# Six shared places for the operands of three products, key and value weights in two loads, and new instruction orders

**Profile.** How to read it: one execution, slowest core, us unless ns; L and a number is a source line. 1 busy time by engine, 2 the same in 40 slices (tenths; PEclk the granted TensorE clock), 3 DMA queues, 4 the chain that set the end, 5 groups by cost and what they waited for, 6 DMA issues and landing times.

```text
span 240.8 us, 5138 instructions
## 1 busy us (share of the span) xinstructions
PE 229.6 (95%) x1726; PEld 170.2 (71%) x1726; DVE 180.4 (75%) x461; ACT 128.2 (53%) x281; POOL 133.1 (55%) x213
## 2 busy tenths in 40 slices
PE   7799969999999899999999999999999999999993
PEld 7696558887868567758758756757667757668881
DVE  6469796646889959588789699988679888755453
ACT  2777978744534552464294555733734464733430
POOL 5246989998898742704847816452814125416520
PEclk9999999999999999999999999999999999999999
DMA  6999997011000000000000000000000200102002
GB/s 190 394 419 374 283 408 262 3 44 44 3 1 3 0 3 0 0 4 0 0 4 1 3 3 0 0 3 1 0 4 0 90 0 4 42 0 91 16 29 87
DMA packets 6649, 16.93 MB, mean 70 GB/s; under 512 B 992, under 2 KB 992, under 8 KB 5856
## 3 DMA queue, kind: packets, MB, share of 16 engines
q1 hardware_dynamic: 6336, 16.60, 19.0%
q10 hardware_dynamic: 288, 0.01, 0.1%
HBM read 14.51 MB, written 2.10 MB: 69 GB/s over the span
## 4 chain that ended last, share of the span: by engine, by line
PE 81%; DVE 8%; DMA 5%; issue 3%; SPq 1%; DVEq 0%
PE bank L1481 42%; PE bank L1472 8%; PE bank L1591 6%; PE bank L1621 5%; PE bank L1542 5%; PE bank L1608 5%; PE bank L1635 3%; PE bank L1529 3%; DMA X<-in_x 3%; DMA wkv<-in_wkv 2%; PE bank L1535 2%; DVE NMHL L1114 2%; PE bank L1613 1%; PE bank L1497 1%; DVE H L1009 1%
## 5 line engine op out<-in xcount | busy, mean ns | idle before, releaser
L1114 DVE TENSOR_REDUCE NMHL<-bank 128x4 f32<-128x512 f32 x64 | 40.2, 682 | 5.3 <-PE bank L1591 5.1
L673 ACT ACTIVATE PT<-bank 128x512 f32<-128x512 f32 x64 | 33.6, 602 | 18.4 <-PE bank L1613 18.3
L605 ACT ACTIVATE XN<-X,shift,rstd 128x512 f32<-128x512 f32 x32 | 25.9, 816 | 11.5 <-POOL shift L392 9.1
L403 POOL TENSOR_TENSOR X<-X,gbias 128x512 f32<-128x512 f32 x16 | 21.6, 1351 | 11.8 <-ACT XN L605 11.8
L1064 DVE SCALAR_TENSOR_TENSOR X<-bank,small,X 128x512 f32<-128x512 f32 x24 | 17.9, 744 | 12.5 <-PE bank L1481 12.5
L1043 DVE BATCH_NORM_STATS2 stats<-X 128x6 f32<-128x512 f32 x32 | 22.0, 687 | 4.2 <-DMA X<-in_x 3.8
L1481 PE MATMUL bank<-w_s,H 128*128 128x512 f32 x96 | 24.6, 404 | 0.0
L1481 PE MATMUL bank<-wo_s,HC 128*128 128x512 f32 x96 | 24.5, 403 | 0.0
L1481 PE MATMUL bank<-wq_s,H 128*128 128x512 f32 x96 | 24.1, 400 | 0.0
L352 POOL TENSOR_TENSOR HC<-UT,HC 128x512 fp32r<-128x512 f32 x8 | 10.3, 1284 | 21.8 <-ACT HC L541 21.8
L1481 PEld LDWEIGHTS bank<-wo_s,HC 128*128 128x128 f32 x96 | 17.6, 189 | 4.9 <-issue 1.1
(11 more groups left out here) (146 smaller groups left out, 470.0 us busy)
## 6 DMA issues: line engine op xcount, KB each, us to landing
X<-in_x SPq DMA_DIRECT2D x8, 256.0 KB, 8.5
ct<-in_ctx_t SPq DMA_DIRECT2D x8, 256.0 KB, 6.7
C<-in_ctx SPq DMA_DIRECT2D x8, 256.0 KB, 6.5
out<-X SPq DMA_DIRECT2D x8, 256.0 KB, 2.0
PT<-in_lora_a SPq DMA_DIRECT2D x1, 1024.0 KB, 8.8
w_raw<-in_w SPq DMA_DIRECT2D x1, 1024.0 KB, 10.9
PT<-in_lora_b SPq DMA_DIRECT2D x1, 1024.0 KB, 12.9
wq_raw<-in_wq SPq DMA_DIRECT2D x1, 1024.0 KB, 15.2
```

What stands on the lines that cost most here:

```text
L403: pool.tensor_tensor(X[:, s], X[:, s], gbias[:, layer // 2], ALU.add).then_inc(on["xb_ready" if layer == 1 else "xb3_ready"], 1)
L605: act.activation(XN[:, n % XNBUF], X[:, s], ACT.Identity, bias=shift[:, layer, s], scale=rstd[:, layer, s]).then_inc(xn_ready[layer], 1)
L673: act.activation(PT[:, 2 * (n % TILES) + n // TILES], bank_of(f"S2_{s}_{n}")[:], ACT.Exp).then_inc(on["exp1_done"], 1)
L1114: dve.tensor_reduce(NMHL[:, s % 2, gp, 0].rearrange("p (g r) -> p r g", g=2)[:, 2 * m:2 * m + 2], bank_of(f"S1_{s}_{n}")[:].rearrange("p ( ...
```

**Starting point.**

- median of three runs: 242.25 us
- the profiled execution, its own time: 242.61 us
- its span in the trace: 240.8 us
- TensorE matmul busy: 229.6 us (95%)
- VectorE busy: 180.4 us (75%)
- ScalarE busy: 128.2 us (53%)
- GpSimd busy: 133.1 us (55%)
- HBM read, written: 14.51 MB, 2.10 MB
- granted TensorE clock, mean: 0.999

**Task.**

```python
x = x + tanh(g_xattn[0]) * cross_attention0(ctx, ctx, layernorm(x))     # over features
x = x + tanh(g_ffn[0])   * lora_linear(layernorm(x), gate, kernel, A, B, A_shared, B_shared)
x = x + tanh(g_xattn[1]) * cross_attention1(layernorm(x), ctx, ctx, positions, Wq, Wk, Wv, Wo)
                           # 32 heads of 16, 8 key heads, rotary positions, softmax
x = x + tanh(g_ffn[1])   * moe_linear(layernorm(x), W_base, b_base, W_gate, W_thr, b_thr, A, B)
                           # base product, 8 experts of rank 16, gates less a threshold
```

**Patch.** Three pairs of places become one ring of six, handed out in the order of a new list; the key and value weights come in two halves behind the second x; thirty warm-up transposes become twenty-six; and the order of steps is new on TensorE, VectorE, ScalarE and GpSimd, with the order of bank uses. The steps themselves are the same. The rest of the sync engine's order stays.

```diff
-QBUF, H2BUF, HCBUF, H3BUF = 2, 2, 2, 2
+QBUF, HTBUF = 2, 6
...
+HT_ORDER = """
+XT2_0 XT2_1 XT2_2 XT2_3 XT2_4 CN_0 XT2_5 CN_1 XT3_0 XT2_6 XT3_1 CN_2 XT2_7 CN_3 XT3_2 CN_4 XT3_3 CN_5 XT3_4 CN_6 XT3_5
+CN_7
+""".split()
+HT_PRODUCT = {"XT2": "Q", "CN": "WO", "XT3": "BASE"}
...
-        H2 = sb("H2", [H2BUF, 2, KC, P], F32R)
-        HC = sb("HC", [HCBUF, 2, KC, P], F32R)
-        H3 = sb("H3", [H3BUF, 2, KC, P], F32R)
+        HT = sb("HT", [HTBUF, 2, KC, P], F32R)
...
+        def ht_frame(stage, s):
+            return HT[:, HT_ORDER.index(f"{stage}_{s}") % HTBUF]
+
+        def ht_before(stage, s):
+
+            n = HT_ORDER.index(f"{stage}_{s}") - HTBUF
+            if n < 0:
+                return None
+            before_stage, before_s = HT_ORDER[n].split("_")
+            return filled_at(f"{HT_PRODUCT[before_stage]}_{before_s}")
...
             load_x(0)
             load_context_turned(0)
-            sp.dma_start(wkv[:], wkv_in).then_inc(on["w_kv_in"], 16)
+            load_x(1)
+            sp.dma_start(wkv[:, 0:2], wkv_in[:, 0:2]).then_inc(on["w_kv_in0"], 16)
+            sp.dma_start(wkv[:, 2:4], wkv_in[:, 2:4]).then_inc(on["w_kv_in1"], 16)
             load_context_turned(1)
             load_context(0)
-            load_x(1)
...
             def outputs_hi(s):
                 act.wait_ge(on["ot_ready"], s + 1)
-                if s >= HCBUF:
-                    act.wait_ge(*filled_at(f"WO_{s - HCBUF}"))
-                copy(HC[:, s % HCBUF, 0], OT).then_inc(on["oh_ready"], 1)
+                if ht_before("CN", s):
+                    act.wait_ge(*ht_before("CN", s))
+                copy(ht_frame("CN", s)[:, 0], OT).then_inc(on["oh_ready"], 1)
...
             def keys_values(s):
                 pe.wait_ge(ctx_t_in[s % TBUF], 16 * (s // TBUF + 1))
-                pe.wait_ge(on["w_kv_in"], 16)
                 bank = take(f"KV_{s}")
                 for c in range(KC):
+                    if not s and c % 2 == 0:
+                        pe.wait_ge(on[f"w_kv_in{c // 2}"], 16)
                     mm = pe.matmul(bank[:, 0:2 * P], ct[:, s % TBUF, c], wkv[:, c], start=(c == 0), stop=(c == KC - 1))
...
-            warm_up(30)
+            warm_up(26)
```

More of the change, by code:

```diff
@@ L483, in _ @@
[L483 to L486, removed]
+            wq_low(1)
+            ln_scale(0, 4)
+            wq_low(2)
+            k_add(3)
+            bias_by_gate(0)
+            ln_scale(1, 1)
+            add_bias(1, 0)
+            add_bias(1, 1)
+            w0_low(3)
+            ln_scale(1, 2)
+            wo_low(0)
+            wo_low(1)
+            ln_scale(1, 3)
+            ln_scale(0, 5)
+            add_bias(1, 2)
@@ new lines, in _ @@
+            ln_scale(0, 6)
+            ln_scale(0, 7)
+            ln_scale(2, 0)
+            wo_low(2)
+            ln_scale(2, 1)
+            wq_low(3)
+            ln_scale(1, 4)
+            add_bias(1, 3)
+            w_base_low(0)
+            w_base_low(1)
+            rotate_queries(0)
+            w_base_low(2)
+            add_bias(1, 4)
+            ln_scale(2, 2)
+            w_base_low(3)
+            ln_scale(1, 5)
+            rotate_queries(1)
+            ln_scale(1, 6)
+            wo_low(3)
@@ L487, in _ @@
+            add_bias(1, 5)
+            add_bias(1, 6)
+            ln_scale(2, 3)
+            rotate_queries(2)
+            bias_by_gate(1)
+            ln_scale(2, 4)
+            ln_scale(2, 5)
             k_add(4)
-            add_bias(1, 6)
             outputs_lo(0)
             rotate_queries(3)
-            ln_scale(2, 4)
+            ln_scale(1, 7)
+            add_bias(1, 7)
             k_add(5)
-            add_bias(1, 7)
+            ln_scale(3, 0)
+            rotate_queries(4)
@@ L722, in _ @@
[L722 to L727, removed]
+            wq_high(3)
+            exp0(1)
+            beff_high(1)
+            hi_of_transposed("XT1", 0)
+            xt0_copy(2)
+            normalize(0, 3)
+            value_heads(3)
+            xt0_copy(3)
+            exp0(2)
+            normalize(0, 4)
             normalize(1, 1)
-            xt0_copy(3)
-            beff_high(1)
+            exp0(3)
@@ L746, in _ @@
             w_base_high(3)
-            normalize(0, 4)
+            normalize(1, 2)
+            experts_b_high()
+            wo_high(3)
             hi_of_transposed("XT1", 2)
-            xt0_copy(4)
+            normalize(0, 5)
+            exp0(4)
             normalize(1, 3)
-            normalize(0, 5)
+            xt0_copy(5)
+            hi_of_transposed("XT1", 3)
             normalize(2, 0)
-            hi_of_transposed("XT1", 3)
+            normalize(0, 6)
             hi_of_transposed("XT2", 0)
-            xt0_copy(5)
@@ L789, in _ @@
             probabilities(0, 6)
+            probabilities(0, 7)
+            normalize(2, 4)
+            hi_of_transposed("XT2", 4)
             queries_hi(2)
             key_blocks(2)
-            probabilities(0, 7)
-            normalize(1, 6)
+            hi_of_transposed("XT1", 6)
+            normalize(2, 5)
             outputs_hi(0)
+            hi_of_transposed("XT2", 5)
+            value_heads(5)
             queries_copy(3)
-            value_heads(5)
             probabilities(1, 0)
@@ L825, in _ @@
             probabilities(2, 7)
-            normalize(2, 5)
             expert_rows(0)
+            queries_hi(4)
             hi_of_transposed("XT3", 0)
-            hi_of_transposed("XT2", 5)
-            queries_hi(4)
+            hi_of_transposed("XT2", 6)
             key_blocks(4)
             normalize(3, 1)
+            experts_to_sbuf(0)
+            value_heads(6)
+            gate_exponentials(0)
+            queries_copy(5)
+            expert_rows(1)
+            hi_of_transposed("XT3", 1)
             outputs_hi(2)
-            queries_copy(5)
-            normalize(2, 6)
+            hi_of_experts(0)
+            value_heads(7)
             probabilities(3, 0)
@@ L863, in _ @@
             probabilities(4, 7)
-            hi_of_experts(0)
+            hi_of_experts(1)
+            key_blocks(6)
             queries_hi(6)
+            normalize(3, 3)
+            queries_copy(7)
             outputs_hi(4)
-            queries_copy(7)
-            experts_to_sbuf(1)
             probabilities(5, 0)
             probabilities(5, 1)
-            gate_exponentials(1)
+            experts_to_sbuf(2)
             probabilities(5, 2)
             probabilities(5, 3)
+            expert_rows(3)
+            hi_of_transposed("XT3", 3)
+            gate_exponentials(2)
+            key_blocks(7)
             probabilities(5, 4)
@@ L1202, in _ @@
             w0_add(2)
+            residual(0, 0)
+            w0_add(3)
             aeff_low(2)
-            w0_add(3)
-            residual(0, 0)
             ln_moments(1, 0)
+            ln_moments(0, 3)
+            beff_low(0)
             aeff_low(3)
+            k_products(3)
+            max0(1)
+            ln_moments(0, 4)
+            probabilities0(1)
+            beff_low(1)
+            lo_of_transposed("XT1", 0)
             residual(0, 1)
             max0(2)
-            ln_moments(0, 3)
+            ln_moments(1, 1)
             probabilities0(2)
-            ln_moments(1, 1)
-            beff_low(0)
-            ln_moments(0, 4)
+            k_products(4)
+            max0(3)
             residual(0, 2)
-            lo_of_transposed("XT1", 0)
+            probabilities0(3)
             ln_moments(1, 2)
-            key_blocks_low(1)
-            k_products(3)
             lo_of_transposed("XT1", 1)
-            beff_low(1)
-            max0(3)
+            max0(4)
             ln_moments(0, 5)
-            probabilities0(3)
-            k_products(4)
             residual(0, 3)
@@ L1279, in _ @@
             max1(1, 3)
-            residual(0, 7)
-            ln_moments(1, 6)
-            ln_moments(1, 7)
+            max1(1, 4)
+            max1(1, 5)
+            tokens_by_block(0, 0)
+            max1(1, 6)
+            max1(1, 7)
+            negative_max(1)
             axt_low(4)
             axt_low(5)
-            tokens_by_block(0, 0)
+            lo_of_transposed("XT2", 3)
+            residual(1, 4)
+            ln_moments(2, 4)
+            residual(1, 5)
+            ln_moments(2, 5)
+            lo_of_transposed("XT2", 4)
+            tokens_by_block(0, 1)
             queries_lo(2)
+            attention_rows(0)
+            lo_of_transposed("XT1", 6)
+            k_products(5)
             key_blocks_low(2)
-            max1(1, 4)
-            max1(1, 5)
-            tokens_by_block(0, 1)
-            max1(1, 6)
-            max1(1, 7)
-            attention_rows(0)
-            residual(1, 4)
-            negative_max(1)
-            k_products(5)
+            lo_of_transposed("XT2", 5)
+            residual(0, 7)
             max_rows(1)
+            ln_moments(1, 7)
             max1(2, 0)
@@ L1334, in _ @@
             max1(3, 7)
+            negative_max(3)
+            residual(2, 1)
```

(178 more changed lines are left out.)

522 lines of the change are left out of this document (220 added, 302 removed).

**Predicted.** The prediction took TensorE to bound the kernel, so only its idle time could be won or made: 242.25 - 2.2 - 0.9 + 1.2 + 0.7 = 241.05 us. It predicted 241.0 us, range 238.8 to 243.4.

**After the run.** Change in run time: +2.2%.

The changed kernel takes 247.44 us, median of four runs (246.16 to 248.72), against 242.09 us for the kernel before (241.9 to 242.37): a ratio of 1.022, with a 95% interval of 1.016 to 1.028. It is 5.35 us slower, outside the range of the forecast. The runs of the changed kernel are of two kinds, by the mean of the granted TensorE clock: 246.16 and 246.82 us at 0.999 and 1.000, and 248.06 and 248.72 us at 0.993 and 0.992.

The account below looks back on a forecast made before the run.

Parts of the forecast that it names:

- New small waits in the middle of the reordered queues: Mid-kernel, across the reordered engine queues: new small waits were expected to add 0.7 us.
- the 2.2 us: Early: TensorE's wait before the first attention's scores, for a bank drained by the second key block's low parts, goes: -2.2 us.
- The other side: Work brought forward makes an in-order engine stand for a late load, twice at 2.2 us: about 243.3 us; slower: chance 0.29.
- The first context product also comes earlier: Early: the product that the sync engine's queue awaits before issuing the fifth x comes earlier; no separate size given.
- The front, no gain: Start: first key product still waits for as many bytes, so the wait for the 5.95 us load stays; no gain.
- The 0.9 us behind the last expert weights' low part: End: this TensorE wait should vanish because the last base product fills the time; -0.9 us.
- The new wait between the last transposes and the last base product: End: new TensorE idle, as the base product's low operand takes 1.284 us on GpSimd behind two copies; +1.2 us.
- The ring: Between attention and output: the ring of six frees waits that the trace hardly shows; put at zero.

**Why the prediction was wrong.**

The forecast was 241.0 us, 1.25 us faster, with a range of 238.8 to 243.4; the changed kernel takes 247.44 us, 5.35 us slower (ratio 1.022, 1.016 to 1.028).

**The main cause.** In the new orders VectorE's multiplication of the attention's rows meets a GpSimd operation, most often the rotation of a later sample's queries, and waits for it, at the head of a stretch of VectorE's work for which TensorE then waits. That is shown by a run: with three waits on GpSimd that hold the rotation back until the multiplication is done, and nothing else changed, the kernel took 244.31 us (ratio 1.0091, 1.0054 to 1.0128). By the medians 3.1 of the 5.35 us were gone. Part of that is the clock: two of the changed kernel's four runs and three of the other's ten had a lower granted clock on the mean (0.991 to 0.993 in place of 0.996 to 1.000). Among the runs at full clock (0.996 and more) the changed kernel is at 246.49 us, 4.4 us over the kernel before, and the three waits gave back 2.3 us of it (to 244.16 us); among those at the lower clock they gave back 2.6 us (248.39 to 245.81). The multiplication of 128x512 elements took 0.69 us in the traces where GpSimd was idle, and 1.65, 1.64 and 1.71 us at the three places of the changed kernel that the waits keep apart (samples 1, 3 and 4); in the kernel before only one of its eight executions was stretched (1.73 us). The Trainium skill has the rule, in "SBUF — State Buffer", section "Who interferes with whom": a VectorE instruction with two SBUF inputs contends with a GpSimd instruction that reads SBUF, the ports that the two engines share are an exclusive lock, and the order of issue decides which of the two blocks. By that rule the trace agrees: the multiplication has both inputs in SBUF, for sample 3 it began 0.2 us after the GpSimd operation, and ended 0.55 us after that one's end.

Why the new orders bring them together can be read from the lists. TensorE's order now has the product of a later sample's queries and then, right behind it, the second half of an earlier sample's values (queries 4 and values 1, 6 and 3, 7 and 4). The first sets off the rotation on GpSimd, the second the rows on VectorE. For queries 6 and values 3 they ended at 155.5 and 156.5 us; the rotation's second operation began at 157.54 us and the multiplication at 157.74 us. That this adjacency is the reason was only argued; no run moved the products. It fits that with the late orders of before only one of the eight multiplications was long, as in the kernel before.

**"New small waits in the middle of the reordered queues I put at 0.7 us."** This is the step that failed. From 101 to 229 us the changed kernel fell 4.0 us further behind. With the same early orders and the same freed loads, the kernel with the ring and the new late orders took 247.46 us and that with three pairs of places and the late orders of before 243.99 us: 3.5 us, or 1.8 us if only runs at full clock are compared (245.79 us, a single run, against 243.99), for the term that was put at 0.7. The figure rested on no row. The range of the multiplication's durations in the kernel before (691 to 1730 ns) would have shown what an order can do here. A busy share doesn't: the waiting multiplication is counted as busy.

**"I expect the 2.2 us to go."** The wait for the second key block's low parts went, as argued. In its place TensorE waits 2.3 us at 22 us for the fourth turned context, as the product that needs it now stands ahead of the second scores. The other side had been named: an in-order engine that stands for a late load. But its price gave 243.3 us, well short, and its sum counts the old gap twice: 241.05 us is already without those 2.2 us, so two new waits of 2.2 us give 245.45 us. The top of the range, 243.4 us, lies just above the lower figure. In some traces the granted clock came down to 1.2 GHz for 3.41 us after this wait. In the changed kernel's, eight matmuls of the key and value product took 2.77 us there, and 1.89 us at 13.7 us, at full clock. Runs of the changed kernel at a granted clock of 0.999 and 1.000 took 246.16 and 246.82 us, those at 0.993 and 0.992, which is what one such stretch makes of the mean, 248.06 and 248.72 us. The kernel before has such runs too (ten of 42), so this isn't a cost of the new orders that a run has shown.

**The loads.** "The first context product also comes earlier" held: the fifth x was issued at 20.04 us, not 22.70. The fifth turned context, behind it, waited for the second scores and went from 23.50 to 28.88 us, and the loads ran dry from 26 to 33 us. It looked like the cause and wasn't the main one: with a fourth place that frees the loads, the changed kernel took 247.46 us, the same median, and some 0.7 us less at either clock. With the late orders of before, which want the sixth sample sooner, the same edit took the median from 247.34 to 243.99 us, but only 1.3 us of that (245.28, a single run, to 243.99) is between runs at full clock.

**The front, no gain.** The forecast had the first key and value product wait as long as before, for as many bytes, and took no gain. In the trace it started 1.6 us sooner (6.1 against 7.7 us), so that step missed. The term of nothing held all the same: by 21 us the changed kernel was 0.2 us behind, as TensorE then waited 0.8 us for the keys' sum and 0.2 us for the lora weights.

**The end.** The 0.9 us behind the last expert weights' low part were expected to vanish, as the last base product was to fill that time; 0.8 us remain. In the new list, as in the old one, the last base product stands ahead of the transposition of those weights. Behind that transposition comes only the product that waits for it, so nothing fills the time. The new wait between the last transposes and the last base product was put at 1.2 us, for the low operand from GpSimd. It is 0.6 us, and for a copy of ScalarE's ahead of the last short expert product; the base product itself hardly waited. The two errors together add 0.2 us to the sum, so the end isn't where the forecast broke.

**The ring.** Its effect was put at zero. No run had the ring alone, so that stays open: the kernels with the new late orders all have it, and those with the late orders of before have three pairs of places. With the three waits put in, the kernel with the ring is 2.3 us over the kernel before, all causes together.

**What is left.** With the rotation apart, 2.3 us over the kernel before remain. The new early orders, with the two weight loads and the shorter warm-up, cost 1.7 us by the run with freed loads and late orders of before; the rest was not isolated. Two multiplications are still long there (1.00 and 1.41 us).

**What to carry to other kernels.**

When the orders of several engines are made anew, look at which pairs of operations will run side by side, VectorE's with two SBUF inputs and GpSimd's above all: an operation's spread of durations in the old trace (here 0.69 to 1.73 us) hints at the price. A busy share of 95% before and after doesn't show it; single slices of the row do, once it has happened (three eights where TensorE waited behind the three meetings). Before blaming the most visible hole, free it and measure: seven microseconds without loads cost about 0.7 us here. And compare runs at the same granted clock: medians of four runs, some with a half-clock stretch and some without, made an edit worth 1.3 us look like 3.35.

**What the runs showed of the hardware.**

A multiplication of 64 elements a partition took 0.22 us with GpSimd idle and 1.17 us with one of its operations running, so the wait goes by the other engine's operation and not by the size. GpSimd loses as well: its next operation, of 256 elements a partition, took 1.06 us when the multiplication got in between, and the same one behind it 0.72 us. The half clock isn't settled by the wait ahead of it: it came after waits of 2.3, 1.8, 1.6 and 1.5 us that began at 22 to 23 us, and not after waits of 2.0, 1.5 and 1.4 us at the same place in the traces of other kernels with the same early order, nor after the 2.2 us at 30 us in the kernel before.
